# Graph network: where banks of summed edges are added to the totals, and which engine makes which one-hots

**Trace summary.** One profiled execution on the slowest core, in us unless ns is written; L12 is line 12 of the kernel. 1 busy time (PEld: TensorE's weight loads), 2 busy tenths in 40 slices (PEclk: granted clock), 3 DMA queues, 4 the chain that ended last, 5 costly groups with the idle time before them and its releaser, 6 DMA issues. The chain is left out here.

```text
span 14866.8 us, 237609 instructions
## 1 busy us (share of the span) xinstructions
PE 7619.2 (51%) x49340; PEld 5813.8 (39%) x49341; DVE 9378.0 (63%) x37882; ACT 4396.3 (30%) x12927; POOL 6945.3 (47%) x7131
## 2 busy tenths in 40 slices
PE   4000000013433334899989998777777763343433
PEld 4000000003423333544454444677777753333333
DVE  6655455454434444999989998566666655555556
ACT  1000000000000001788868887444544440000001
POOL 3645545566666664000000000566666656666665
PEclk5555555555555555899989999899999985555555
DMA  4433333383211112333323333333333432222222
GB/s 110 151 100 105 103 97 106 102 116 53 46 45 46 46 45 58 86 99 99 98 69 98 98 98 86 104 106 106 106 105 105 106 89 67 68 68 68 68 68 69
DMA packets 1501997, 1286.19 MB, mean 87 GB/s; under 512 B 419162, under 2 KB 1364861, under 8 KB 1501213
## 3 DMA queue, kind: packets, MB, share of 16 engines
q1 hardware_dynamic: 1044628, 690.15, 19.2%
q0 software_dynamic: 224352, 469.74, 11.9%
q10 hardware_dynamic: 232626, 122.48, 3.1%
HBM read 1121.05 MB, written 160.62 MB: 86 GB/s over the span
## 5 line engine op out<-in xcount | busy, mean ns | idle before, releaser
L900 POOL DMA_INDIRECT work<-q_tab,pay_a x1760 | 1773.1, 1007 | 2646.0 <-DMA q_tab<-work 1691.3
L1441 PE MATMUL ps<-work 128*96 128x512 bf16 x9024 | 2628.7, 382 | 0.0
L1822 DVE TENSOR_TENSOR big<-big,ps 128x128 f32 (+1 forms) x5280 | 1499.8, 284 | 1456.6 <-issue 993.4
L867 POOL DMA_INDIRECT edges_a<-work,big x1660 | 1685.4, 1015 | 1337.2 <-DMA work<-in_edge_attr_dram 706.1
L2091 DVE TENSOR_SCALAR work<-work 128x512 bf16<-128x512 f16 x7896 | 2285.4, 356 | 3.4 <-PE ps L1441 3.2
L900 POOL DMA_INDIRECT work<-h_tab,pay_a x1760 | 1677.9, 953 | 931.1 <-issue 485.1
L900 POOL DMA_INDIRECT work<-in_x_dram,pay_a x1760 | 1686.1, 958 | 857.7 <-issue 501.1
L1437 PE MATMUL ps<-big,work 128*128 x9024 | 1876.8, 208 | 274.6 <-issue 162.8
L1311 PE MATMUL ps<-work 128*128 128x128 f32 x3520 | 911.6, 436 | 1562.3 <-DVE work L1814 639.9
L1591 PE MATMUL ps<-work 128*128 128x129 f32 x3520 | 915.9, 441 | 1128.1 <-DVE work L1814 493.1
L2041 DVE TENSOR_SCALAR work<-work,iota_p 128x512 f32<-128x512 bf16 (+1 forms) x880 | 379.1, 431 | 1759.4 <-remote 1681.9
(11 more groups left out here) (378 smaller groups left out, 15551.1 us busy)
## 6 DMA issues: line engine op xcount, KB each, us to landing
work<-pair_lo SPq DMA_DIRECT2D x2256, 128.0 KB
work<-edges_a SPq DMA_DIRECT2D x440, 256.0 KB
work<-lo_rows SPq DMA_DIRECT2D x880, 128.0 KB
pay_a<-key_rows SPq DMA_DIRECT2D x166, 640.0 KB
work<-in_edge_attr_dram ACTq DMA_DIRECT2D x166, 640.0 KB
work<-in_x_dram,pay_a POOLq DMA_INDIRECT x1760
work<-q_tab,pay_a POOLq DMA_INDIRECT x1760
work<-h_tab,pay_a POOLq DMA_INDIRECT x1760
```

The costliest lines, as they stand in the source:

```text
L867: pool.indirect_dma_start(out=edges_a, out_offset=bass.IndirectOffsetOnAxis(ap=pos_a[:, s % POS, j:j + 1], axis=0), in_=stage_a[:, k, j, : ...
L900: pool.indirect_dma_start(out=ring[:, at:at + width], out_offset=None, in_=table, in_offset=bass.IndirectOffsetOnAxis(ap=pay[:, e, 1:2], a ...
L1441: m = pe.matmul(ps[0:H3, 4 + kk // QUADS_G, :], lhsT=pair_msg[:, kk % 4, j * H3:(j + 1) * H3], rhs=pair_hot[:, kk % 4, j, :], start=kk % Q ...
L1822: dve.tensor_tensor(o, o, tile_sums, ALU.add).then_inc(p.acc, 1)
```

**Starting point.**

| what | value |
|---|---|
| time, median of three | 14823.09 us |
| profiled execution, its own time / span | 14869.26 / 14866.8 us |
| VectorE / TensorE / ScalarE / GpSimd busy, whole span | 63% / 51% / 30% / 47% |
| L2091 VectorE wide one-hots, x7896 | 2285.4 us, mean 356 ns, idle before 3.4 us |
| L1437 weight loads, x9024 | 883.6 us, idle before 936.6 us, of it 932.2 us "issue" |
| L1056 ScalarE message copy, 384 columns, x2256 | 1078.3 us, mean 478 ns |
| L1065 and L1067 ScalarE one-hot, two steps (6500 to 7500 us) | mean 711 and 722 ns |
| L900 GpSimd, one gather issued (first pass) | mean 958 ns |

**Reference program.**

```python
N, E, D, H = (12500, 200000, 128, 32)
def _gin_layer(x, src, dst, W1, b1, g1, be1, W2, b2, g2, be2):
    agg = jax.ops.segment_sum(x[src], dst, num_segments=x.shape[0])
    h = (x + agg) @ W1 + b1
    h = jnp.maximum(h, 0.0)
    h = _bn(h, g1, be1)
    h = h @ W2 + b2
    h = _bn(h, g2, be2)
    return jnp.where(h > 0, h, NEG_SLOPE * h)
h = _gin_layer(x, src, dst, W1_0, b1_0, g1_0, be1_0, W2_0, b2_0, g2_0, be2_0)
h = _gin_layer(h, src, dst, W1_1, b1_1, g1_1, be1_1, W2_1, b2_1, g2_1, be2_1)
```

**Patch.** A bank is no longer added by VectorE. ScalarE copies it to one of two buffers in SBUF, and GpSimd, which loads the span's number, issues a DMA that adds the buffer to the totals; each such DMA waits until the one before has landed. VectorE makes wide one-hots two quads behind the turned ones, where it was one, into eight buffers, where there were four. ScalarE makes the last one-hot of quads 0, 2 and 5 of a lap, where it was quads 0, 1, 4 and 5. The stage after a layer waits for the last of the DMAs. The eight buffers' second half lies in a free part of a larger tile. Hunks that only rename semaphores or drop a constant tile are left out.

```diff
--- before.py
+++ after.py
@@ -490,7 +492,8 @@
         span_row = take((PAIR_GROUPS,), I32)[0:1, :]
         iota_s = take((SPAN,), F16)
         ident_h = take((P,), BF16)
-        pair_one = take((1,))
+        flush_a = take((2, SPAN))
+        pair_hot_b = carver(side, NB * H + NB * H3 // 2 + 4 * P)((4, 4, SPAN), BF16)
 
 
         work_xin = carver(work, 3616)
...
@@ -576,7 +579,7 @@
 
 
         LIST_AT, CMP_AT = 50, 74
-        ACT_HOT, LATE = 2, 3
+        ACT_QUADS, LATE = (0, 2, 5), 3
         BATCHES = QB // 4
         assert BATCHES * 4 == QB and BATCHES + 6 <= NSTEPS + 2
 
...
@@ -593,13 +596,17 @@
             region, at = {4: (junk_w, 0), 9: (junk_w, 5 * P), 6: (junk_w, 10 * P), 8: (junk_s, 0), 7: (junk_s, 4 * P), 5: (junk_x, 0)}[j]
             return region[:, at:at + w]
 
+        def hot_of(k):
+
+            return pair_hot[:, k, :, :] if k < 4 else pair_hot_b[:, k - 4, :, :]
+
         def columns_in(l, k, u):
 
             return u * 2 + (GROUPS + l * (QUADS // 4 + 1) + k // 4 + 1)
 
         def hots_of_act(l, k, u):
 
-            return u * (4 * ACT_HOT) + (l * (QUADS // 4) + k // 4) * (2 * ACT_HOT) + 2 * (k % 4) + 2
+            return u * (2 * len(ACT_QUADS)) + (l * (QUADS // RING) * (2 * len(ACT_QUADS)) + 2 * ACT_QUADS.index(k) + 2)
 
         def turn_bank(i):
 
...
@@ -911,11 +918,30 @@
             for b in range(QB):
                 pool.indirect_dma_start(out=got_rows(b), out_offset=None, in_=tile_rows,
                                         in_offset=bass.IndirectOffsetOnAxis(ap=tile_sel[:, b:b + 1], axis=0)).then_inc(pairs.got, 16)
+            def load_span(group):
+                _, v = nc.values_load_multi_w_load_instructions(
+                    span_row[0:1, bass.ds(group, 1)], ONLY_POOL, min_val=0, max_val=SPANS - 1,
+                    skip_runtime_bounds_check_because="each group of pairs belongs to one of the SPANS spans")
+                return v[0]
+
+            def add_groups(l):
+                for n in range(2):
+                    pool.wait_ge(sums.ownc[n], (l + 1) * ((SPANS + 1 - n) // 2))
+
+                def step(s, k, u):
+                    v = load_span(s)
+                    pool.wait_ge(sums.acc, s + (TILES + l * PAIR_GROUPS + 1))
+                    wait(pool, sums.added, s * 16 + l * PAIR_GROUPS * 16)
+                    pool.dma_start(acc_t[0:H3, bass.ds(v * SPAN, SPAN)], flush_a[0:H3, k, :], accum_op=ALU.add).then_inc(sums.added, 16)
+                run_steps(pool, PAIR_GROUPS, 2, 0, step)
+
             for s in range(NSTEPS):
                 split(s, n0.pev, 0)
-
+            pool.wait_ge(pairs.lo, 64)
+            add_groups(0)
             for s in range(NSTEPS):
                 split(s, gin.zev, 1)
+            add_groups(1)
             for k in range(2):
                 pool.wait_ge(n2.tab[k], n2.half + NSTEPS // 2 * 16)
             gathers(p3, q_tab, D, pay_a_i, p3.hmm, 0, rows)
...
@@ -1051,25 +1077,34 @@
                     act.activation(pair_at[:, k * 4:k * 4 + 16], pair_dst[:, bass.ds(first * 4, 16)], ACT.Copy).then_inc(sums.pst, 1)
 
                 def step(s, k, u):
+                    if live(s, QUADS):
+                        pair(s, k, u)
+                    g, (kg, ug) = s - 7, back(k, u, 7, RING)
+                    if kg % QUADS_G == 0 and live(g, QUADS):
+                        n = kg // QUADS_G
+                        act.wait_ge(sums.mm, g + (GROUPS + l * QUADS + QUADS_G))
+                        wait(act, sums.added, ug * 32 + (n + l * PAIR_GROUPS - 1) * 16)
+                        act.activation(flush_a[0:H3, n, :], ps[0:H3, 4 + n, :], ACT.Copy).then_inc(sums.acc, 1)
+
+                def pair(s, k, u):
                     act.wait_ge(sums.smm, s + (l * QUADS + 1))
                     wait(act, sums.mm, s + (GROUPS + l * QUADS - 3))
                     act.activation(pair_msg[:, k % 4, :], ps[:, k % 4, 0:4 * H3], ACT.Copy).then_inc(sums.staged, 1)
                     if k % 4 == 2:
                         wait(act, sums.oh, s + (GROUPS + l * QUADS - 2))
                         columns(s + 2, (k + 2) % RING)
-                    if k % 4 < ACT_HOT:
-                        hot = pair_hot[:, k % 4, 3, :]
+                    if k in ACT_QUADS:
+                        hot = hot_of(k)[:, 3, :]
                         done = hots_of_act(l, k, u)
-                        if k % 4 == 0:
-                            act.wait_ge(sums.pst, columns_in(l, k, u))
+                        act.wait_ge(sums.pst, columns_in(l, k, u))
                         act.activation(hot, iota_s[:, :], ACT.Abs, scale=-1.0, bias=pair_at[:, k * 4 + 3:k * 4 + 4]).then_inc(sums.hot, 1)
                         act.wait_ge(sums.hot, done - 1)
-                        act.activation(hot, hot, ACT.Relu, scale=-1.0, bias=pair_one).then_inc(sums.hot, 1)
+                        act.activation(hot, hot, ACT.Relu, scale=-1.0, bias=1.0).then_inc(sums.hot, 1)
                 act.wait_ge(pairs.cells, 5)
                 act.wait_ge(sums.pst, GROUPS + l * (QUADS // 4 + 1))
                 act.wait_ge(sums.oh, GROUPS + l * QUADS)
                 columns(0, 0)
-                run_steps(act, QUADS, RING, 0, step)
+                run_steps(act, QUADS, RING, 7, step)
 
             def root(n, b):
                 count = (BATCH[b][1] - BATCH[b][0]) * BSTEP
...
@@ -1426,7 +1461,7 @@
                     if live(g, QUADS):
                         if not live(s, QUADS):
                             pe.wait_ge(sums.oh, g + (GROUPS + l * QUADS + 1))
-                        if kk % 4 < ACT_HOT:
+                        if kk in ACT_QUADS:
                             pe.wait_ge(sums.hot, hots_of_act(l, kk, gu))
                         else:
                             pe.wait_ge(sums.staged, g + (l * QUADS + 1))
...
@@ -1438,7 +1473,7 @@
                             if j == 3:
                                 m.then_inc(sums.smm, 1)
                         if live(g, QUADS):
-                            m = pe.matmul(ps[0:H3, 4 + kk // QUADS_G, :], lhsT=pair_msg[:, kk % 4, j * H3:(j + 1) * H3], rhs=pair_hot[:, kk % 4, j, :],
+                            m = pe.matmul(ps[0:H3, 4 + kk // QUADS_G, :], lhsT=pair_msg[:, kk % 4, j * H3:(j + 1) * H3], rhs=hot_of(kk)[:, j, :],
                                           start=kk % QUADS_G == 0 and j == 0, stop=kk % QUADS_G == QUADS_G - 1 and j == 3)
                             if j == 3:
                                 m.then_inc(sums.mm, 1)
...
@@ -1494,7 +1529,7 @@
 
             def gin_pe(l):
                 g = gin
-                pe.wait_ge(sums.acc, TILES + (l + 1) * PAIR_GROUPS)
+                pe.wait_ge(sums.added, 16 * (l + 1) * PAIR_GROUPS)
                 for c in range(PCH):
                     for h in range(4):
                         at = h * PART + c * PW
...
@@ -2086,17 +2109,11 @@
                     if live(q, QUADS):
                         if kq % 4 == 0:
                             dve.wait_ge(sums.pst, columns_in(l, kq, uq))
-                        wait(dve, sums.mm, q + (GROUPS + l * QUADS - 3))
-                        for j in range(3 if kq % 4 < ACT_HOT else 4):
-                            ins = dve.tensor_scalar(pair_hot[:, kq % 4, j, :], iota_s[:, :], pair_at[:, kq * 4 + j:kq * 4 + j + 1], None, ALU.is_equal)
+                        wait(dve, sums.mm, q + (GROUPS + l * QUADS - 7))
+                        for j in range(3 if kq in ACT_QUADS else 4):
+                            ins = dve.tensor_scalar(hot_of(kq)[:, j, :], iota_s[:, :], pair_at[:, kq * 4 + j:kq * 4 + j + 1], None, ALU.is_equal)
                         ins.then_inc(sums.oh, 1)
-                    if flush:
-                        dve.wait_ge(sums.mm, g + (GROUPS + l * QUADS + QUADS_G))
-                        wait(dve, sums.acc, group + (TILES + l * PAIR_GROUPS))
-                        at = acc_t[0:H3, bass.ds(v * SPAN, SPAN)]
-                        dve.tensor_tensor(at, at, ps[0:H3, 4 + kg // QUADS_G, :], ALU.add).then_inc(sums.acc, 1)
-                run_steps(dve, QUADS, RING, 8, step)
-                dve.wait_ge(sums.acc, TILES + (l + 1) * PAIR_GROUPS)
+                run_steps(dve, QUADS, RING, 2, step)
 
 
             def gin_dve(l):
```

More of the change, by code:

```diff
@@ L23 @@
 ONLY_PE = (mybir.EngineType.PE,)
+ONLY_POOL = (mybir.EngineType.Pool,)
 P = 128
@@ L76, in __init__ @@
         self.pst, self.oh, self.mm, self.acc = own["pst"], own["oh"], own["mm"], own["acc"]
+        self.added = sem("z_added")
         self.own, self.ownc = sem("z_own"), [sem("z_ownc0"), sem("z_ownc1")]
@@ L523, in gnn_program @@
         WIDE = [(c, h) for c in range(PCH) for h in range(4)]
-        s_init, s_const = sem("s_init"), sem("s_const")
-        TILE_NO, IDENT0, KEY_TAB, IDENT, BEFORE, ONES, FILL0, FILL1, FILL, EARLIER0, EARLIER = range(1, 12)
+        s_const = sem("s_const")
+        PADDED, TILE_NO, IDENT0, KEY_TAB, IDENT, BEFORE, ONES, FILL0, FILL1, FILL, EARLIER0, EARLIER = range(1, 13)
```

(14 more changed lines are left out.)

**Estimate beforehand.** The prediction took VectorE to bound the dense layers: 282 laps at 0.94 us less give 265 us, of which it took 225 us, with the DMA chain just fitting, for 14600 us (range 14545 to 15200; 0.64 faster).

**After the run.** The kernel now needs 1.8% more time.

The changed kernel takes 15088.0 us (median of five, 14981.5 to 15130.03), the kernel before 14818.71 us (five runs, 14784.71 to 14823.97). The ratio is 1.0178, with a 95% interval of 1.0157 to 1.0199: 269 us slower. A lap took 10.65 us in the first layer and 10.72 us in the second; now it takes 11.59 and 11.46 us (start to start of the turned one-hots, over 132 laps of each layer). That is 0.84 us on average, and 282 laps give 237 us; from the first turned one-hot of the two layers to the last it is 249 of the 269 us.

A forecast was written before the change was run, and what follows sets the result against it.

The forecast's parts named there:

- VectorE as the bound: In the two dense layers: VectorE, busy 399.97 of 400 us, sets the pace; its floor falls by 265 us.
- the term for TensorE: In the dense layers: TensorE's own address loading may keep part of VectorE's 265 us, so 225 us is taken.
- The link of the chain: GpSimd's chained adding DMAs: one link takes about 4.4 us and fits, barely, within the 4.87 us of four quads.
- The landing: An adding DMA of 192 KB should need about 3.2 us, interpolated from plain transfers, beside 0.96 us of issue.
- The hold on GpSimd's issue: GpSimd's DMA issue: slow beside a VectorE that never rests, one possible reason for a link of 6.0 us.
- strongest way to a slower kernel: In the DMA chain: a link of 6.0 us costs 378 us more, time 15200 us; chance of slower 0.28.
- ScalarE with two bank copies more and one pair less: Per lap, ScalarE gains two copies of about 0.6 us, loses a pair of 1.43 us, and doesn't become the limit.
- VectorE's cost of a one-hot: On VectorE, 0.263 us per one-hot start to start; 37 of them make 9.73 us a lap, where it was 10.67.

**Why the prediction was wrong.**

**The main cause.** The DMAs that add the banks make the kernel slower, and the relief of VectorE brings nothing to set against that. With all of the change but these DMAs the kernel took 14850.27 us, where the kernel before took 14852.06 us beside it; with them it took 15088.0 us where the kernel before took 14818.71, 1.8% more.

**VectorE as the bound: the step that failed.** A faster kernel was forecast, 14600 us. The prediction read a VectorE that was busy 399.97 of 400 us as the limit, worked out 265 us from its one-hots and additions, and took off 40 us for TensorE. VectorE was full, but it was not alone. TensorE's queue had a cycle of its own: for each quad a register load of 0.33 us, the waits and eight matmuls, 1.25 to 1.38 us in all, and 1.64 us where a lap ends. That is about 10.65 us for eight quads, beside VectorE's 10.67, and it stayed so without the adding DMAs, when VectorE had 30 of 400 us to spare. The sign stood in the table of before: 0.41 us of "issue" a quad ahead of TensorE's weight loads, of 936.6 us in all only 4.4 us put down to anything else. A wait for VectorE would have shown VectorE as the releaser; this "issue" came back with each quad and was mostly the queue's own register load. The prediction named it as a risk of some of the gain, and it was all of the gain: without adding DMAs, and with TensorE taking fixed blocks so that it loads no registers, the kernel took 14586.15 us, 266 us less than the kernel before, at 9.72 us a lap, just the floor worked out for VectorE. The arithmetic on VectorE was right; the term for TensorE, 40 us, should have been the whole 265 us.

**The link of the chain: mis-sized.** The prediction put a link (one adding DMA, from its issue to the next) at 4.4 us, under the 4.87 us of four quads. With the register loads left out and two wide one-hots of each quad on VectorE, which left VectorE free a third of the time, it took 5.1 us. In the second layer of the changed kernel it averaged 5.76 us. The landing was estimated well for the changed kernel: 0.96 us of issue and 3.2 us after it, where its DMAs land a median of 4.2 us after the issue's start. As the 3.2 us were interpolated from plain transfers of other queues, that is in part luck, and in the kernel with the 5.1 us it was 4.5 us. What was missing is the way from the landing to the next issue, 0.6 us in the trace where 0.2 us had been left for it, and the hold on the issue.

**The hold on GpSimd's issue: named, not priced.** The prediction's strongest way to a slower kernel had "slow issue beside a VectorE that never rests" as one of three reasons for a link of 6.0 us, with 15200 us. In the second layer it came true, and it belonged into the middle of the forecast. That the measured 15088.0 us lies near 15200 is in part luck, for in the first layer the chain had time to spare. The timeline of the changed kernel's second layer (start us, us, operation, idle before):

```profile
8200.31 0.87 DVE L2114 TENSOR_SCALAR big<-work 128x512 bf16<-128x512 f16 x3
...
8200.81 3.38 POOL L935 DMA_DIRECT2D big<-work  x1 [3.70 <-DMA big<-work]
...
8203.72 0.34 DVE L2108 TENSOR_SCALAR work<-work,iota_p 128x512 bf16<-128x512 bf16 x1
...
8204.27 0.88 DVE L2114 TENSOR_SCALAR work<-work 128x512 bf16<-128x512 f16 x3 [0.20 <-ACT work L1077]
...
8207.78 0.87 POOL L935 DMA_DIRECT2D big<-work  x1 [3.60 <-DMA big<-work]
```

The first issue starts amid one-hots and lasts 3.38 us, to 8204.19; VectorE's stream ended at 8204.06, 0.13 us before. Of the 564 issues 181 took over 1 us, and 180 of these ended 0.11 to 0.13 us after VectorE fell idle; the others took 0.8 to 1 us. With two one-hots of each quad on VectorE in place of three or four (and register loads left out in both kernels) the time fell from 15589.92 to 14648.63 us, and no issue lasted over 1.71 us. By the Trainium skill, "SBUF — State Buffer", section "A bandwidth-pool intuition that's wrong (but worth ruling out)", a DMA that GpSimd issues is blocked until the VectorE operation ends and about 115 ns more, since GpSimd can't write descriptors while VectorE holds the port pair that they share. The trace agrees with the 115 ns; but here a whole stream of one-hots held the issue, and not one operation.

A running stream is not enough for a hold, though. In the changed kernel 281 issues began amid one-hots that started at most 0.27 us apart; 181 were held, and 100 took 0.79 to 0.9 us. Of those beside one-hots for the second four buffers 176 of 195 were held, beside the first four 4 of 85; but with the register loads and some one-hots left out, 51 of 54 were held beside the first four. What decides it, no run shows, nor why the first layer had 42 long issues and the second 139.

**Register loads that wait for a DMA: not foreseen at all.** In the first layer the chain had slack (in a stretch of 400 us GpSimd waited 313.6 us for banks and 18.6 us for its last DMA), and the kernel was still slow, 11.59 us a lap. TensorE's register loads took up to 1.2 us where they had taken 0.33, together 122 us more in that layer, and all of the long ones overlapped an adding DMA's transfer. When VectorE made two wide one-hots of each quad, so that hardly an issue was held up, the kernel still took 15155.89 us, 308 us over the kernel before beside it, with 11.64 us a lap; that is 0.94 to 1.01 us more than without the DMAs, and the lateness of the loads makes 0.93 to 1.01 us of it. With the block numbers moved from partition 0 to partition 96, which the DMAs don't touch, the lateness fell from 163 to 26 us; the time stayed at 15125.38 us, 278 us over the kernel before beside it, because the chain of DMAs then set the pace in both layers. So two limits stand at nearly the same height, about 5.8 us for a bank either way: TensorE's queue with late loads in the first layer, the chain of held-up DMAs in the second. That partition 0's own traffic is what delays the load is the likely reading; how the load and the DMA meet, no run shows.

**What was right.** ScalarE with two bank copies more and one pair less is not the limit: in the kernel without adding DMAs it waits for TensorE and is busy 314.01 of 400 us. Its bank copy takes 0.58 us, estimated at 0.6. And VectorE's cost of a one-hot, 0.263 us from start to start, gave its floor to 0.01 us a lap (9.73 us, 9.72 measured).

**What to carry to other kernels.**

A full engine is the bound only if the others have slack in their own queues: add up the neighbour's cycle from its register loads, waits and branches, and look at what a recurring "issue" is made of, before the gain on the full engine is counted. Work that is moved to GpSimd's DMA queue beside an unbroken VectorE stream has to be priced with an issue that may last as long as that stream (whether deeper buffers for VectorE lengthen the hold was not tested), and a chain in which each DMA waits for the last is priced from one issue to the next. When two limits end at the same height, curing one shows nothing in the time; it shows in the trace.

**What the hardware showed that was not expected.**

- GpSimd's issue of one DMA took 0.79 us or, where a running VectorE stream held it, about 3 us in the changed kernel and up to 10.6 us without register loads (more at the start of a layer, 14.5 us at most); a held issue ended 0.12 us after the stream's first gap.
- TensorE's register load from SBUF, 0.33 us, took up to 1.2 us while a DMA read and wrote 96 rows of 2 KB that included its partition, and was late by 26 us in all, in place of 163, from partition 96 (longest 0.72 us).
- Taking the register loads away alone, with the adding DMAs in place, made the kernel slower still: 738 us over the kernel before beside it, where the changed kernel was 269 us over. VectorE then ran on without a gap until ScalarE, which waited for the held DMA, let it run out of columns, and the chain paid for it.
